# Transposing each pair of tiles' rows one tile sooner in a two-layer expert kernel

**Profiler page.** How to read it: one execution, slowest core, us unless ns; L and a number is a source line. 1 busy time by engine, 2 the same in 40 slices (tenths; PEclk the granted TensorE clock), 3 DMA queues, 4 the chain that set the end, 5 groups by cost and what they waited for, 6 DMA issues and landing times.

```text
span 974.9 us, 17268 instructions
## 1 busy us (share of the span) xinstructions
PE 661.1 (68%) x5696; PEld 465.0 (48%) x5696; DVE 450.5 (46%) x1258; ACT 351.3 (36%) x861; POOL 422.3 (43%) x417
## 2 busy tenths in 40 slices
PE   2777887878878675666888848882363565678770
PEld 0345555545445454554555536661253354556550
DVE  1676668665753435222343338465221634334444
ACT  1556554543432333332454424241131232234440
POOL 3454444473461345554333332035362274554440
PEclk9899989897976776886999979995585787779995
DMA  6000699992000211222333132001203311525407
GB/s 259 22 13 13 103 160 160 158 158 47 18 21 10 54 36 52 58 54 80 103 105 103 49 124 63 1 1 33 65 32 62 55 44 45 105 60 118 93 29 260
DMA packets 81207, 73.76 MB, mean 76 GB/s; under 512 B 9264, under 2 KB 70841, under 8 KB 80737
## 3 DMA queue, kind: packets, MB, share of 16 engines
q1 hardware_dynamic: 71792, 54.51, 27.4%
q0 software_dynamic: 8896, 17.47, 5.6%
q10 hardware_dynamic: 432, 0.68, 0.2%
HBM read 35.37 MB, written 38.16 MB: 75 GB/s over the span
## 4 chain that ended last, share of the span: by engine, by line
PE 24%; issue 19%; DVE 5%; DMA 4%; ACT 3%; another core or an unknown queue 3%; POOL 3%; SPq 1%; POOLq 0%; ACTq 0%; DVEq 0%
PE bank L1292 6%; PE bank L1277 4%; PE bank L1279 3%; PE bank L1278 3%; PE bank L1284 2%; PE bank L1325 1%; DMA fetched<-results 1%; PE bank L1259 1%; DVE xl L909 1%; DVE X L956 1%; DMA results<-work,rowbuf 1%; PE bank L1327 1%; DMA spare<-b_dram 1%; PE bank L1145 1%
## 5 line engine op out<-in xcount | busy, mean ns | idle before, releaser
L608 POOL DMA_INDIRECT results<-work,rowbuf x142 | 138.4, 975 | 215.9 <-ACT work L750 87.2
L915 DVE SCALAR_TENSOR_TENSOR work<-work,rowbuf,bank 128x256 f32<-128x256 f32 x142 | 68.1, 480 | 203.0 <-ACT work L740 145.8
L1277 PE MATMUL bank<-Wh,xl 128*128 x142 | 78.1, 550 | 100.0 <-DVE xl L909 37.1
L1292 PEld LDWEIGHTS bank<-W,work 128*128 128x128 f32 x568 | 94.3, 218 | 55.0 <-issue 45.1
L1292 PE MATMUL bank<-W,work 128*128 x568 | 104.8, 314 | 21.8 <-ACT work L745 13.6
L1145 PE MATMUL bank<-half 128*128 128x384 bf16 x484 | 109.9, 376 | 9.2 <-DVE work L922 6.3
L740 ACT ACTIVATE work<-bank 128x256 f32<-128x256 f32 x142 | 54.5, 384 | 155.5 <-PE bank L1279 92.3
L1277 PEld LDWEIGHTS bank<-Wh,xl 128*128 128x128 f32 x142 | 30.4, 214 | 121.9 <-issue 121.9
L1145 PEld LDWEIGHTS bank<-half 128*128 128x128 bf16 x484 | 52.1, 112 | 44.7 <-issue 16.6
L622 POOL DMA_INDIRECT region<-rows_a,where x64 | 63.3, 989 | 22.9 <-issue 20.4
L553 POOL TENSOR_TENSOR rstd_m<-var_m,C 128x4 f32<-128x4 f32 x16 | 16.5, 1034 | 112.5 <-DVE var_m L812 112.5
(11 more groups left out here) (230 smaller groups left out, 1262.9 us busy)
## 6 DMA issues: line engine op xcount, KB each, us to landing
region<-pad SPq DMA_DIRECT2D x16, 1040.0 KB
rowbuf<-region SPq DMA_DIRECT2D x142, 65.0 KB
fetched<-results SPq DMA_DIRECT2D x16, 512.0 KB, 4.5
spare<-w1gv_dram SPq DMA_DIRECT2D x8, 640.0 KB
spare<-b_dram SPq DMA_DIRECT2D x71, 64.0 KB
results<-work,rowbuf POOLq DMA_INDIRECT x142
work<-w_dram SPq DMA_DIRECT2D x8, 256.0 KB, 2.7
W<-w_dram SPq DMA_DIRECT2D x2, 1024.0 KB, 12.0
```

The costliest lines, as they stand in the source:

```text
L608: pool.indirect_dma_start(results[layer], bass.IndirectOffsetOnAxis(ap=at, axis=0), ysb[:, T % YRING, :], None, bounds_check=PAIRS - 1, oo ...
L915: v.scalar_tensor_tensor(out=hh[:, i % 2, :], in0=sg[:, i % 2, :], scalar=rowbuf[:, i % RING, GATE_AT:GATE_AT + 1], in1=bank[:, b, FF:2 * FF],
L1277: mm(bank[:, b, :], low, wh, start=True, stop=False)
L1292: last = mm(bank[:, b, 0:P], hT[:, i % 2, ft * P:(ft + 1) * P], W2[layer][:, bass.ds(experts[i] * FT + ft, 1), :].rearrange("p a n -> p (a ...
```

**Starting point.**

- median of 3 runs: 967.04 us (962.99 to 967.79)
- profiled execution, its own time: 976.7 us
- its span, first to last instruction: 974.9 us
- mean granted TensorE clock: 0.844 of full speed
- busy: PE / DVE / POOL / ACT: 661.1 / 450.5 / 422.3 / 351.3 us
- tiles of the first layer, first to last `up`: 336.33 to 566.46 us
- tiles of the second layer, first to last `up`: 698.62 to 946.25 us

**Reference program.**

```python
x = x + attention(ln(x))              # windows of 64 tokens, 16 heads of 8 channels
t = tokens(x)                         # 4096 tokens of 128 channels
t = t + moe0(ln(t))                   # 8 experts, top 2: (silu(t w1) * (t w3)) w2, weighted by the gates
x = image(t)
x = x + whiten(ln(x)) * gamma + beta  # covariance in groups of 32 channels, 3 Newton steps
t = tokens(x)
t = t + moe1(ln(t))                   # 8 experts, top 2: a silu-gated pair behind a linear layer, with biases
```

**Patch.**

`xt` is put two steps ahead of its pair's first `up` and no longer one, except that no `xt` comes before the step that the first one has. The steps of the second group's puts in the second layer end at 14 and no longer at 15, since the `xt` of tile 8, which needs these rows, now stands in step 14. No instruction is added or taken away; only the order on the engines differs.

```diff
-PUT1 = {0: (4,) * 16, 1: tuple(8 + n // 2 for n in range(16)), 2: tuple(19 + n // 2 for n in range(16)),
+PUT1 = {0: (4,) * 16, 1: tuple(8 + n * 7 // 16 for n in range(16)), 2: tuple(19 + n // 2 for n in range(16)),
...
         if t % 2 == 0:
-            yield at[t] - 1, "xt", layer * PAIRS_MOE + t // 2
+            yield max(at[t] - 2, at[0] - 1), "xt", layer * PAIRS_MOE + t // 2
```

**Predicted.** The prediction took waits, chiefly TensorE's for `xl`, to bound the kernel, with GpSimd's scatters limiting mixed stretches. Gains of 15 + 11.5 + 4.5 + 5 + 0 = 36 us gave 967.0 - 36 = 931 us, range 919 to 950.

**Outcome.** Faster: a run takes 3.4% less time than it did.

The changed kernel takes 932.62 us (median of 4 runs, 928.96 to 939.4) against 967.14 us (4 runs): ratio 0.966, 95% interval 0.960 to 0.972, 34.5 us faster. The forecast was 931.0, its range 919 to 950. In another comparison the same kernel came to 937.27 us, ratio 0.969 (0.964 to 0.974). The profiled execution took 928.96 us.

The account below looks back on a forecast made before the run.

Parts of the forecast that it names:

- The pair: Clean pairs: the 1.16 us wait for `xl` goes, 0.26 comes back, net 0.90; new pair 3.47 us.
- First layer, clean: 15: First layer, 448 to 574 us: 18 waits at 0.9, less about 1 us, gain 15 us, bounds 10 and 16.1.
- The tail: 13.5 - 2 = 11.5: Second layer, 881 to 949 us: 13.5 us of waits less 2, gain 11.5 us, bounds 5 and 14.3.
- the 2 us for landed scatters: Second layer's tail: 2 us taken off, by choice, as result buffers must have landed after 6.9 and not 8.7 us.
- 0 to 28: 5: First layer's mixed stretch, 336 to 448 us: a quarter of 20.9 us of waits, gain 5 us, bounds 0 and 16.
- 71 to 95, the group starts: 0: Second layer, 694 to 832 us: later `up` behind new rows offset by other gains; 0, bounds -7 (a gain) and +8.
- The rival of a dear wait there: Tiles 8 and 24, second layer: row waits idle TensorE, stretch runs at 1.2 GHz; slower, 988 us, chance 0.05.
- 832 to 881: 4.5: Second layer's mixed stretch, 832 to 881 us: five pairs at 0.9, gain 4.5 us, bounds 0 and 8.
- A gap closed on TensorE pays only until GpSimd is full: Mixed stretches: GpSimd's scatters, 1.27 us each, limit the gain; worth 84 us of 112 and 37 of 49.
- The fourth group's rows were waited for, as foreseen: Second layer, fourth group's start: TensorE now comes sooner to this `xt` and will wait 3 to 4 us.
- The sum: Whole kernel: 15 + 11.5 + 4.5 + 5 + 0 = 36 us gained, from 967.0 to 931 us.
- the rival in which the clock falls: Second layer, 747 to 881 us: idle waits for rows put TensorE at 1.2 GHz; slower, 988 us, chance 0.05.

Follow-up runs that it names:

- The experiment with `hT` sooner: Changed kernel with `ht` put directly behind `up` in each step, ahead of `dn`; 938.19 us, ratio 0.962 to the kernel before.
- eight buffers: Changed kernel with eight result buffers (`YRING`) in place of four; 933.47 us, ratio 0.959 to the kernel before.
- the kernel with few puts: Changed kernel without 12 of the 16 puts of the second layer's fourth group, result not right; tiles 24 to 40 take 31.2 us, not 49.5.

**Why the prediction was right, point by point.**

- **The pair.** Foreseen 3.47 us, `dn` 0.92 behind `up`; measured 3.48, and 0.98 and 0.92. The waits of `up` for `xl` are gone, and what took over is `hT` with the weight load behind it, as said. The experiment with `hT` sooner confirms it.
- **First layer, clean: 15.** Measured 15.5 between tiles 28 and 70, and 15.4 and 15.2 in two other kernels with the same order.
- **The tail: 13.5 - 2 = 11.5.** Measured 9.3. The mechanism is right, the 2 us for landed scatters were too few: eight buffers give back 2.8. Without them it is 12.1, so the 13.5 were 1.4 too many as well.
- **0 to 28: 5.** Measured 4.4: the six kernels with the early `xt` here and `ORDER` as it was (one of them with eight buffers) take 114.6 on average (112.1 to 116.0), the five without it 119.0 (117.3 to 120.1).
- **71 to 95, the group starts: 0** (bounds 7 of gain and 8 of loss). Measured 0 within what can be told: 132.0 on average of five kernels with the whole change there (130.3 to 133.6), 133.8 of four with the order of before (132.3 to 134.4). The mechanism was wrong in part. The first `up` behind the rows is later, 7.04 and 6.25 us where I said 8 to 9, but it costs nothing that can be told. The rival of a dear wait there is out: with the `xt` of group starts left where it was, the time is the same.
- **832 to 881: 4.5** (bounds 0 and 8). This is the step that failed: measured 1.1 and 2.1 us more, outside the bounds (50.1 on average of four kernels with the whole change there, 48.3 of four without). I had said that the stretch gains what the fourth group's last put gains, and gave five pairs at 0.9 for it. The last put gained nothing: it starts 37.8 and 38.1 us behind the `up` of tile 95 in the two profiles of the changed kernel and 37.0 before (37.9 on average of those four kernels with the change, 36.9 of the four without). "A gap closed on TensorE pays only until GpSimd is full" stood in my text, but I reckoned 12 us of GpSimd's idle time as free to use. They were not: the idle time came in pieces in which GpSimd waited for results that were themselves late, 11.4 us of it in front of line 608 before and 14.2 after. That its own scatters made them late is argued from the kernel with few puts. The fourth group's rows were waited for, as foreseen: 0.95 + 1.20 us in the one profile, 1.88 + 1.30 in the other, against 3 to 4.
- **The sum.** 36 foreseen, 34.5 between the medians (27 to 39 by the interval), 31.4 in the second comparison, 29.9 between the two profiles from tile 0 on. By the stretches the terms are 15.5 + 9.3 + 4.4 and nothing that can be told from the rest, some 29 us. The mechanism of the clean parts and their size were right, and they carry most of the gain; that the median came within 2 us of 931 is in part luck, since the 4.5 of 832 to 881 and 2.2 of the tail were not there. The Trainium skill (TensorE: Matmul & The Clock Gate, HAM oscillation) had stood behind the rival in which the clock falls: over the same tiles the granted clock was 0.99 before and 1.00 after in the first clean part, 1.00 and 0.98 in the tail, and 0.79 and 0.73 from tile 79 to 95, a stretch that took as long as before; the rival did not come about.

**What to carry over.**

When an operand is ready a fixed time after an engine's own step, moving that step one piece of work ahead removes the whole wait, and the price is found by asking what is late next in the same timeline (here `hT`, 0.22 us, foreseen to 0.01 us a pair). Before counting on such a gain in a mixed stretch, ask whether an engine with a long queue of fixed steps stands still there because of its own backlog; its idle share is then not spare. And subtract starts of the same piece of work, not spans: here the part ahead of the change alone moved a span by 12 us and more.

**What the hardware showed that I had not expected.**

While GpSimd runs scatters 1.28 us apart, ScalarE and VectorE stand for 2 to 3 us at a time in front of instructions whose operands, by the profile's ends, are ready, and where I looked the other engine's signal is noted that late. 18.4 us of such waits with no releaser lie in 793 to 842 us, and none in the same tiles with 12 puts fewer. In the same stretch one of SP's issues of a load took 0.72 us, against 0.33 in the earlier trace rows:

```profile
798.22 0.72 SPq L504 DMA_DIRECT2D spare<-b_dram  x1
```

The Trainium skill (Trainium Architecture — The Big Picture, What this means for kernel authors) says that engine lanes and DMA ports of the on-chip memory can't contend with each other. No run here tests that. The runs show only that the puts go with these waits; by what path stays open, and no experiment here separates the scatters' issue from their traffic. The start of tile 0 is the second surprise: 318 to 339 us with nearly the same code ahead of it, whose cause I did not look for.
